# Gated graph network: new state turned by block transposes on VectorE and a trip through DRAM

## What was changed

VectorE now turns the new state by 32x32 block transposes into `turned`. The Sync engine writes `turned` to DRAM and, once that has landed, reads it back by four DMAs of 32 partitions each into `tok` (`ytok` after the last step), so that every block comes to its place. TensorE's transposes and ScalarE's copies of their results go, but for those of the very last group. TensorE's aggregation for the next slot is placed after the second `ps_c` product, ScalarE's tanh goes to the end of the slot it belongs to, and VectorE's update of `h` is done by halves, with the split of `a` between them. The norm reads `ytok` and is done some slots later. Besides the lines below, the loads of `x` and `h0` are issued in the same order slot by slot, and the two stores of a pair in slots 3 and 4 of the next.

```diff
-        tok = [sb(f"tok{s}", [P, GB, D]) for s in range(STREAMS)]
+        turned = [sb(f"turned{s}", [P, GB, NQ, Q, C]) for s in range(STREAMS)]
+        tok = [sb(f"tok{s}", [P, GB, P, C]) for s in range(STREAMS)]
+        ytok = [sb(f"ytok{s}", [P, GB, P, C]) for s in range(STREAMS)]
+        back = [nc.dram_tensor(f"back{s}", (GB, NQ, Q, NQ, Q * C), F32, kind="Internal").ap()
+                for s in range(STREAMS)]
...
+            def swap(q):
+                qi, qk = q
+                s, t = where(qk)
+                sp.wait_ge(turn_done, by_slot(qi, qk, C - 1))
+                sp.dma_start(back[s].rearrange("b i f j e -> (i f) b (j e)"),
+                             turned[s].rearrange("p b j e c -> p b (j e c)")
+                             ).then_inc(sent[s], 16)
+                sp.wait_ge(sent[s], sent_by(qi, t))
+                to, landed = (tok[s], tok_in[s]) if t < T - 1 else (ytok[s], ytok_in[s])
+                for j in range(NQ):
+                    sp.dma_start(to[j * Q:(j + 1) * Q, :, :, :].rearrange("f b (i e) c -> f (b i) (e c)", i=NQ),
+                                 back[s][:, :, :, j, :].rearrange("b i f e -> f (b i) e")
+                                 ).then_inc(landed, 16)
...
+            def slot(i, k, first, last):
+                q = before(i, k)
+                if q:
+                    swap(q)
...
-            def transpose_result(q, end=False):
-                qi, qk = q
-                s, _ = where(qk)
-                if not end:
-                    pe.wait_ge(h_done, once_by_slot(qi, qk))
-                for j in range(2):
-                    if end:
-                        pe.wait_ge(end_h_done, j + 1)
-                    for b in range(GB // 2 * j, GB // 2 * (j + 1)):
-                        for c in range(C):
-                            col = (b % (GB // 2)) * D + c * P
-                            last = pe.transpose(ps_a[:, j, col:col + P], h[s][:, c, b * N:(b + 1) * N],
-                                                ident[:, :])
-                    last.then_inc(t_done, 1)
...
             def aggregate(i, k):
                 s, t = where(k)
-                started = not (isinstance(i, int) and i == 0)
                 if t == 0:
                     pe.wait_ge(x_loaded[s], i * 16 + 16)
-                state = x_in[s] if t == 0 else tok[s]
-                for c in range(C):
-                    if t == 0 and started:
-                        pe.wait_ge(y_copied, by_group(i - 1, s, C) - (C - 1 - c))
+                else:
+                    pe.wait_ge(tok_in[s], tok_in_by(i, t - 1))
+                for c in range(C):
                     for b in range(GB):
-                        if t > 0 and c == 0 and b % (GB // 2) == 0:
-                            pe.wait_ge(tok_copied, by_fed(i, k - STREAMS, b // (GB // 2)))
-                        mm = pe.matmul(ps_a[:, c, b * N:(b + 1) * N], state[:, b, c * P:(c + 1) * P],
-                                       adj[:, :], start=True, stop=True)
+                        state = (x_in[s][:, b, c * P:(c + 1) * P] if t == 0
+                                 else tok[s][:, b, :, c])
+                        mm = pe.matmul(ps_a[:, c, b * N:(b + 1) * N], state, adj[:, :], start=True, stop=True)
                     mm.then_inc(a_done, 1)
...
-                if not start_up:
-                    transpose_result(before(i, k))
                 if start_up:
                     pe.wait_ge(w_ready, 4)
                 for o in range(C):
                     if not start_up:
                         pe.wait_ge(tanh_done, by_slot(*before(i, k), o))
                     gate(ps_c, o, "w5", a, True, False)
-                if not (last and k == SLOTS - 1):
-                    aggregate(*after(i, k))
                 if start_up:
                     pe.wait_ge(w_ready, 5)
                 pe.wait_ge(rh_lo_done, by_slot(i, k, 1))
                 for o in range(C):
                     gate(ps_c, o, "u5", rh, False, True).then_inc(c_done, 1)
+                if not (last and k == SLOTS - 1):
+                    aggregate(*after(i, k))
...
-                if q:
-                    tanh(q)
-                    qs, qt = where(q[1])
                 for o in range(C):
                     act.wait_ge(u_done, by_slot(i, k, o))
                     nc.scalar.activation(u[:, o, :], ps_r[:, o, :], ACT.Copy).then_inc(u_copied, 1)
+                    if q and where(q[1])[1] < T - 1:
+                        qs, _ = where(q[1])
+                        act.wait_ge(h_done, by_slot(*q, o))
+                        nc.scalar.activation(feat[qs][:, 0, o, :], h[qs][:, o, :], ACT.Copy
+                                             ).then_inc(feat_hi_done, 1)
...
-                if q and qt < T - 1:
-                    for j in range(2):
-                        act.wait_ge(t_done, by_slot(*q, j))
-                        half = slice(GB // 2 * j, GB // 2 * (j + 1))
-                        nc.scalar.activation(tok[qs][:, half, :],
-                                             ps_a[:, j, :].rearrange("p (b d) -> p b d", d=D), ACT.Copy
-                                             ).then_inc(tok_copied, 1)
-                elif q:
-                    copy_y(q)
...
+                tanh(i, k)
...
+            def turn(q, c):
+                qi, qk = q
+                s, t = where(qk)
+                if c == 0 and t > 0:
+                    dve.wait_ge(tok_in[s], tok_in_by(qi, t - 1))
+                elif c == 0 and not (isinstance(qi, int) and qi == 0):
+                    dve.wait_ge(ytok_in[s], ytok_in_by(qi - 1))
+                dve.wait_ge(h_done, by_slot(qi, qk, c))
+                nc.vector.transpose(turned[s][:, :, :, :, c].rearrange("p b j e -> p (b j) e"),
+                                    h[s][:, c, :].rearrange("p (n f) -> p n f", f=Q)
+                                    ).then_inc(turn_done, 1)
...
+            def begin(i, k, first):
+                q = before(i, k)
+                last_step = where(q[1])[1] == T - 1
+                stats_of = (i - 1, k - 2) if k in (2, 3) and not first else None
+                diff(q, 0, stats_of)
+                if stats_of:
+                    mean_and_var(*stats_of)
+                scale_by_z(q, 0)
+                diff(q, 1)
+                new_h(q, 0)
+                split_a(i, k, 0)
+                scale_by_z(q, 1)
+                if last_step:
+                    add_x(q, 0)
+                split_a(i, k, 1)
+                new_h(q, 1)
+                turn(q, 0)
+                if last_step:
+                    add_x(q, 1)
+                turn(q, 1)
...
-                if not (last and k == SLOTS - 1):
-                    split_a(*after(i, k))
...
+                if k in (1, 2) and not first:
+                    norm_stats(i - 1, k - 1)
+                if k in (3, 4) and not first:
+                    normalise(i - 1, k - 3)
...
```

More of the change, by code:

```diff
@@ L49, in gated_graph_kernel @@
     PASSES = ((0, 0), (0, 1), (1, 0))
+    Q = 32
+    NQ = P // Q
     with ExitStack() as ctx:
@@ L101, in gated_graph_kernel @@
         h0_loaded = [sem(f"h0_loaded{s}") for s in range(STREAMS)]
+        sent = [sem(f"sent{s}") for s in range(STREAMS)]
+        tok_in = [sem(f"tok_in{s}") for s in range(STREAMS)]
+        ytok_in = [sem(f"ytok_in{s}") for s in range(STREAMS)]
         stored = [sem(f"stored{s}") for s in range(STREAMS)]
@@ L113, in gated_graph_kernel @@
         z_done = sem("z_done")
-        t_done = sem("t_done")
         c_done = sem("c_done")
+        end_t_done = sem("end_t_done")
         tanh_done = sem("tanh_done")
@@ L123, in gated_graph_kernel @@
         feat_hi_done = sem("feat_hi_done")
-        tok_copied = sem("tok_copied")
-        y_copied = sem("y_copied")
+        end_y_copied = sem("end_y_copied")
         h0_hi_done = sem("h0_hi_done")
@@ L135, in gated_graph_kernel @@
         h_done = sem("h_done")
+        turn_done = sem("turn_done")
         feat_lo_done = sem("feat_lo_done")
@@ L140, in gated_graph_kernel @@
         var_ready = sem("var_ready")
-        var_eps = sem("var_eps")
-        rstd_ready = sem("rstd_ready")
         norm_done = sem("norm_done")
@@ L145, in gated_graph_kernel @@
         end_h_done = sem("end_h_done")
+        var_eps = sem("var_eps")
+        rstd_ready = sem("rstd_ready")
         def by_slot(i, k, c):
             return i * (C * SLOTS) + (C * k + c + 1)
-        def once_by_slot(i, k):
-            return i * SLOTS + (k + 1)
         def by_fed(i, k, c):
@@ L158, in by_group, with sent_by, tok_in_by, ytok_in_by @@
             return i * (STREAMS * each) + each * (s + 1)
+        def sent_by(i, t):
+            return i * (T * 16) + (t + 1) * 16
+        def tok_in_by(i, t):
+            return i * ((T - 1) * NQ * 16) + (t + 1) * (NQ * 16)
+        def ytok_in_by(i):
+            return i * (NQ * 16) + NQ * 16
         def before(i, k):
@@ L173, in h_of @@
             return h0[s] if t == 0 else h[s]
```

(181 more changed lines are left out.)

## The program it belongs to

```python
# x (128, 128, 256) float32; adj (128, 128); T = 3 steps; in_mat = out_mat = adj
h = x
for _ in range(T):
    a_in = jnp.einsum('nm,bmd->bnd', in_mat, h)
    a_out = jnp.einsum('nm,bmd->bnd', out_mat, h)
    av = jnp.concatenate([a_in, a_out], axis=-1)
    z = sigmoid(_lin(av, w3_w, w3_b) + _lin(h, u3_w, u3_b))
    r = sigmoid(_lin(av, w4_w, w4_b) + _lin(h, u3_w, u3_b))
    hv = tanh(_lin(av, w5_w, w5_b) + _lin(r * h, u5_w, u5_b))
    h = (1.0 - z) * h + z * hv
out = layernorm(x + h)
```

## Baseline

| | before |
|---|---|
| median of 3 runs | 1624.61 us (1621.84 to 1624.68) |
| profiled execution, span | 1618.7 us |
| TensorE matmul busy | 1599.4 us (99%) |
| TensorE weight load busy | 1333.7 us (82%) |
| VectorE busy | 1103.3 us (68%) |
| ScalarE busy | 927.4 us (57%) |
| GpSimd busy | 95.6 us (6%) |
| moved by DMA | 52.75 MB, 33 GB/s |
| chain of waits that ended last | PE 99% |

### Profiler output for the unedited kernel

One profiled execution on the slowest core, in us unless ns is written; L12 is line 12 of the kernel. 1 busy time (PEld: TensorE's weight loads), 2 busy tenths in 40 slices (PEclk: granted clock), 3 DMA queues, 4 the chain that ended last, 5 costly groups with the idle time before them and its releaser, 6 DMA issues.

```text
span 1618.7 us, 21958 instructions
## 1 busy us (share of the span) xinstructions
PE 1599.4 (99%) x8064; PEld 1333.7 (82%) x8064; DVE 1103.3 (68%) x1684; ACT 927.4 (57%) x1538; POOL 95.6 (6%) x73
## 2 busy tenths in 40 slices
PE   8999999999999999999999999999999999999996
PEld 7888888888888888888888888888888888888885
DVE  6676676766767667676675766758577685766766
ACT  5555555555565555556555555655556565555553
POOL 0000010000100001010010100101000010000100
PEclk9999999999999999999999999999999999999998
DMA  3011010110101101011010110101101010010100
GB/s 132 1 37 42 13 65 0 39 39 13 65 0 39 39 13 65 0 39 39 13 65 0 39 39 13 65 0 39 39 14 63 0 45 32 26 52 10 43 1 26
DMA packets 14850, 52.75 MB, mean 33 GB/s; under 512 B 1776, under 2 KB 1904, under 8 KB 14832
## 3 DMA queue, kind: packets, MB, share of 16 engines
q1 hardware_dynamic: 14112, 50.93, 8.8%
q10 hardware_dynamic: 720, 1.58, 0.3%
HBM read 35.72 MB, written 16.78 MB: 32 GB/s over the span
## 4 chain that ended last, share of the span: by engine, by line
PE 99%; DVE 0%; DMA 0%; ACT 0%; POOL 0%; issue 0%; SPq 0%; DVEq 0%; POOLq 0%
PE ps_r L232 33%; PE ps_c L232 33%; PE ps_z L232 17%; PE ps_a L269 11%; PE ps_a L251 5%; DMA x_in<-x_tok 0%; DVE cand L575 0%; DVE cand L579 0%; DVE h L583 0%; DVE y L500 0%; POOL rstd L610 0%; DVE stats L489 0%; ACT cand L339 0%; DVE h L587 0%; ACT y L351 0%
## 5 line engine op out<-in xcount | busy, mean ns | idle before, releaser
L232 PE MATMUL ps_c<-rh,u_parts 128*128 128x512 f32 x1152 | 292.1, 402 | 0.0
L232 PE MATMUL ps_c<-a,w_parts 128*128 128x512 f32 x1152 | 290.5, 400 | 0.0
L232 PE MATMUL ps_r<-a,w_parts 128*128 128x512 f32 x1152 | 284.7, 395 | 0.0
L232 PE MATMUL ps_r<-feat,u_parts 128*128 128x512 f32 x1152 | 284.0, 395 | 0.0
L232 PE MATMUL ps_z<-a,w_parts 128*128 128x512 f32 x1152 | 283.8, 394 | 0.0
L433 DVE TENSOR_TENSOR a<-ps_a,a 128x512 fp32r<-128x512 f32 x192 | 132.6, 691 | 195.3 <-ACT a L358 194.1
L232 PEld LDWEIGHTS ps_r<-a,w_parts 128*128 128x128 f32 x1152 | 216.1, 188 | 52.7
L232 PEld LDWEIGHTS ps_z<-a,w_parts 128*128 128x128 f32 x1152 | 215.9, 187 | 52.9
L232 PEld LDWEIGHTS ps_r<-feat,u_parts 128*128 128x128 f32 x1152 | 216.4, 188 | 51.9
L232 PEld LDWEIGHTS ps_c<-rh,u_parts 128*128 128x128 f32 x1152 | 209.2, 188 | 43.5
L232 PEld LDWEIGHTS ps_c<-a,w_parts 128*128 128x128 f32 x1152 | 209.0, 188 | 43.2
(11 more groups left out here) (39 smaller groups left out, 1257.3 us busy)
## 6 DMA issues: line engine op xcount, KB each, us to landing
x_in<-x_tok SPq DMA_DIRECT2D x32, 512.0 KB, 4.6
out<-y SPq DMA_DIRECT2D x32, 512.0 KB, 2.6
h<-x_feat SPq DMA_DIRECT2D x31, 512.0 KB, 3.2
raw_w<-w_t SPq DMA_DIRECT2D x2, 512.0 KB, 7.2
raw_u<-u_t ACTq DMA_DIRECT2D x2, 256.0 KB, 6.6
h<-x_feat ACTq DMA_DIRECT2D x1, 512.0 KB, 5.7
raw_w<-w_t ACTq DMA_DIRECT2D x1, 512.0 KB, 8.7
adj<-adj_t SPq DMA_DIRECT2D x1, 64.0 KB, 2.8
```

The costliest lines, as they stand in the source:

```text
L232: last = pe.matmul(ps[:, o, :], wt[name][:, w, c, o * P:(o + 1) * P], parts[:, d, c, :], start=begin and c == 0 and n == 0, stop=end and c ...
```

## Timing with the edit

Run time went up by 1.2%.

The changed kernel takes 1643.79 us (median of 4 runs, 1640.68 to 1646.20), the kernel before 1624.45 us beside it; the ratio is 1.0125, 95% interval [1.0112, 1.0138]. It is 19 us slower. The profiled execution took 1644.51 us by the device clock, with a span of 1642.7 us.

A forecast was written before the change was run, and what follows sets the result against it. TensorE was taken to bound the kernel before; after, four slots of six at 17.3 us, waiting on the DRAM trip, and two at 15.95 average 16.85 us, giving about 1640 us, range 1543 to 1800 us, slower with chance 0.54.

The forecast's parts named there:

- the loss that it forecast: Four slots of six wait for the state's return through DRAM; slots average 16.85 us, 0.2 us more than before.
- What bounds the kernel, and what the change takes away: TensorE, busy 99%, sets 16.63 us a slot; removing 0.87 us of transposes would leave 15.76 us, if nothing else held it.
- The trip through DRAM: Store and read-backs of 512 KB before the next aggregation: 3.3 us out, 7 us back, 0.6 us issuing, about 10.9 us.
- the forecast's mix: DMA engine time per piece: some 60 ns for 1 KB store pieces, 40 ns for 256-byte read-back pieces.
- the forecast's own condition: A trip under 9.4 us hides behind TensorE, leaves it the only limit, and the kernel ends near 1545 us.
- From the trip to the slot: In four slots of six, 6.4 us to the second block transpose plus a 10.9 us trip make 17.3 us.
- The two slots that aggregate `x_in`: These slots don't wait for the trip; they last 15.95 us with a little wait for `a`'s low part.

## Review

### Why the prediction was right on the time and wrong on the cause

The forecast was 1640 us against 1643.79 measured, slower as said. The number was luck: the loss that it forecast wasn't there, and a loss of the same size that it didn't see was. (A slot is one step of one of the two groups that run interleaved; an iteration has six, 0 to 5. TensorE's aggregation at the end of slots 1 to 4 reads `tok`, which comes back from DRAM; that of slots 5 and 0 reads `x_in`. The trip is the Sync engine's store of the turned state to DRAM and its four read-backs.)

**What bounds the kernel, and what the change takes away: right.** The forecast took 16.63 us a slot before and 15.76 us without the transposes; free slots measured 15.88 us, the rest being the aggregation from `tok`, 1.88 us instead of 1.78. With the `h0` loads issued ahead of the trip and the residual add placed after `a`'s second low part, the kernel took 1550.80 us, where the forecast had 1542 to 1545 us for a TensorE that waits for nothing.

**What was not seen, and is the main cause of the measured outcome.** The change put the loads of `h0`, for the group that comes next, behind the trip in the Sync engine's order. In the stretch that was read, the load was issued 5.7 us after its buffer was free, landed at 814.33 us in a slot whose aggregation began at 813.55 us, and held ScalarE's split of `h0`, the tanh behind it and VectorE's update. The start of the next trip hangs on that update and the next `h0` load on that trip, so from one store to the next there were 19.2 us, without any product of TensorE's. Slots 5, 0 and 1 took 16.82, 19.47 and 17.34 us in place of 15.88, 6.0 us an iteration, some 90 us in all. With the two loads alone issued ahead of the trip the kernel took 1557.09 us, 87 us less, and was 4.0% faster than the kernel before. Of the gain from the transposes nothing was wrong; it was given back, and more, in three slots of six.

**The trip through DRAM: the step that failed.** It was put at 10.9 us, from 60 ns for each 1 KB piece of the store and 40 ns for each 256-byte piece of the read-backs, for which no row stood, and was to make four slots of six last 17.3 us. It measured a median of 7.7 us: 2.9 us for the store, 1.4 us until the last of the four read-backs is issued, and 3.4 us for that to land. Over the whole kernel the added packets took some 25 ns each of a DMA engine (32.9% of 16 engines' 1642.7 us for 264,912 packets, less the 8.8% of 1618.7 us for the 14,112 of before), against the 44 ns that the forecast's mix comes to. The way from the end of the products to the end of the second block transpose was put at 6.4 us and measured 5.8, with ten VectorE operations and not eight, as the two splits of `a` stand between them; the first of the ten starts before the products end. A trip under 9.4 us was the forecast's own condition for about 1545 us. The condition held: `tok` had landed some 2.2 us before TensorE wanted it, and in no slot did TensorE wait for it.

**From the trip to the slot: wrong too.** The forecast took 6.4 and 10.9 us, counted from the end of one slot's products to the aggregation at the end of the next, as the length of every waiting slot, 17.3 us. TensorE waits only after a slot's products, when the way to the next trip has already begun, so from its own numbers two such slots in a row take 15.76 and 17.3 us (an estimate), 16.5 us each, which is less than the 16.63 us of before. A run shows it: with the store done twice and the `h0` loads ahead, the trip lasted 10.7 us, near the forecast's 10.9; the first slot that waited took 17.02 us, the next three 16.30 to 16.36 us, and the kernel 1599.24 us, still faster than the kernel before by 1.35%. So a trip of the forecast's price would not by itself have made the kernel slower.

**The two slots that aggregate `x_in`: right but for the `h0` loads.** The forecast gave them 15.95 us, with a little wait for `a`'s low part through the residual add. They took 16.82 and 19.47 us because of the `h0` loads, and 15.94 and 16.05 us with the loads moved. There, taking the add out of the way brought another 6.3 us for the kernel. With the loads left where the change put them it brought nothing that can be measured, though TensorE waited 0.6 us less for `a` in the slot 0 that was read and its clock did not fall there.

### What to carry to other kernels

When a DMA that waits on another one is put into an engine's instruction stream, everything written behind it starts later by the whole wait, also transfers that have nothing to do with it: list them, and issue those whose buffers are free ahead of it. Look not only for the new chain's own deadline but for old chains that it is now part of; here the store, the `h0` load, the tanh and the next store took 19.2 us beside a TensorE that needs 15.9. When you price a wait, ask also what has already begun before it: a trip too long by 1 us need not cost 1 us in each slot. Removing an idle gap or a low-clock stretch of the busiest engine gains nothing while a chain that leaves that engine out sets the pace: look for it in the chain of waits first.

### What the runs showed of the hardware

- Small pieces were cheaper than feared: 512 KB read back from DRAM in pieces of 256 bytes, by four DMAs of 128 KB, landed some 4.8 us after the first issue (median), against 3.2 us for one load of 512 KB in the kernel before. Each of the four holds the Sync engine for about 0.5 us.
- VectorE's block transpose of 128x512 float32, with a step of two elements in its output, took a mean of 695 ns, as much as a two-input operation of that size (most at 682 to 692 ns).
- Weights read with a step of two elements (`tok`) cost a little: the aggregation's 16 matmul records took 1.88 us instead of the 1.78 us of before, and the slots that aggregate from `tok` 15.87 us against 15.79 us of those that read `x_in`, when nothing else held them.
- In one slot 0 the granted clock fell to 0.63 on average over the 4.6 us after two idle times of TensorE, 0.95 and 1.96 us, with 3.0 us of products between them; in a slot 0 of the run with the residual add placed later, after 1.08 and 1.36 us, it stayed at 1.00. "TensorE: Matmul & The Clock Gate" of the Trainium skill, in the part on the clock gate, has two levels, 1.2 and 2.4 GHz, set by how busy the engine has been recently; the trace agrees, with 0.63 as a mixture of the two.
